# Two GAT layers on one core: the segment maximum over tiles taken wholly on VectorE, and two matmuls in place of three for the first node's factors

## The chip, the core and the metric

One core of a Trainium2 chip runs the whole program in one launch. The metric is device time in microseconds (us); the median of three runs of the kernel before is 3507.98 us, from 3499.1 to 3510.27. Engines are named as the profile names them: PE (TensorE, with PEld for its weight loads), DVE (VectorE), ACT (ScalarE), POOL (GpSimd) and SP (SyncE).

## What is computed

A graph with 6250 nodes of 256 features and 106250 edges sorted by target goes through a convolution layer and then, twice, through a graph attention (GAT) layer with four heads. Only the GAT layer is touched by the change:

```
z  = (x @ W).reshape(n, HEADS, ODIM)
el = sum(z * al, -1);  er = sum(z * ar, -1)
e     = leaky_relu(el[src] + er[dst])
e_max = segment_max(e, dst)
ex    = exp(e - e_max[dst])
alpha = ex / segment_sum(ex, dst)[dst]
out   = segment_sum(z[src] * alpha, dst) + x + b
out   = elu(out)
```

## The kernel before

The front stage normalises the nodes, stores rows and tables, and works out flags of where the target changes between neighbouring edges (`tile_flags`, `run_flags`). Then come the convolution stage and `gat_stage` for layer 0 and layer 1, each an own block of five engine programs that meet by semaphores.

In `gat_stage` the edges are cut into 104 groups of 1024. A group is eight tiles of 128 edges, one edge to a partition. One step `v` treats one group, and four steps are a quad. `all_steps` (L816) runs the quads in a loop and the last quad after it. POOL's only work in a step is eight indirect gathers (L1663), one tile each, from `z_rows` into `zg[v % 4]`. Four of them wait for `half_summed`, the other four for `part_summed`, both of step `v - 4`, and the first for `idx_ready`, the edge sources that ACT stages (L831).

For each group the four heads' scores of a tile are `el + er` (`scores`, L1876, lines L1883 and L1886 on DVE). PE transposes them to lanes by edges (`transpose_scores`, L1696), 36 lanes for four heads and nine entries, eight tiles and one carried from the group before. The maximum over a node's edges is a forward scan and a backward scan along each lane, with the tiles of a lane joined in between:

- `within_tiles` (L1889): two scans over 128 edges that give each tile's end values;
- `line_up` (L1700): PE brings the 36 ends into one row by two matmuls with `perm`; `over_tiles` (L1897): two scans along that row; `hand_back` (L1709): PE puts them back on lanes by two matmuls;
- `into_tiles` (L1904) and `finish_tiles` (L1912): the two scans over 128 edges with those start values, and `fd`, how far the first node's maximum has risen;
- `transpose_max` (L1717) on PE, `differences` (L1920, L1922) on DVE.

After that ACT takes the exponentials (L1609, L1610), DVE scales the even tiles' rows (`scale_even_rows`, L1931, two instructions at L1929) and ACT the odd ones (L1625, sixteen instructions), PE sums a group into its window (`tile_sums` L1730, `window_sums` L1744), and DVE adds the window to the sums in SBUF (`add_window`, L1944). `factors` (L1721) gives the factor by which the sums so far of the group's first node shrink: for each half of the features a matmul, and one for the denominators.

The order of the work is written out by hand in each engine's `step`. DVE's step is L2018 to L2057: `over_tiles(v+1)`, `scale_first(v-1)`, `add_window(v-1)`, `one_hots(v+3)` (three comparisons at L849, L1858, L854), `node_picks(v)` (L861), `into_tiles(v+1)`, `place_er(v+3)` (L1871), `finish_tiles(v+1)`, `scores(v+2)`, `differences(v+1)`, `scale_even_rows(v+1)`, `within_tiles(v+2)`. PE's step is L1805 to L1831, ACT's L1614 to L1639, SP's L1533 to L1549. Once a quad a block of 256 finished nodes is normalised and stored in between: `denominators` (L1952, the reciprocal at L1959), `spread` on PE (L1754, matmuls at L1760), `node_state` (L1961), `clear_sums` (L1972, L1974), `exponential` on ACT, `elu`, `table` or `to_rows`. SP loads the flags of a coming group (`load_seg`, L1497), two DMAs.

Of the kernel before, what the change touches and what calls it, by code (L numbers as in the profile page):

```python
# [20 lines left out]
ACT = mybir.ActivationFunctionType  # L21
# [3 lines left out]
P = 128  # L25
# [28 lines left out]
LANES = HEADS * (G + 1)  # L54
# [17 lines left out]
def allocate(nc, ctx, io):  # L72
# [16 lines left out]
    m.run_flags = dram("run_flags", (NG, 2 * LANES))  # L89
# [26 lines left out]
    m.lane_sel = sb("lane_sel", [LANES, 2 * P + HEADS])  # L116
    m.perm = sb("perm", [LANES, 2 * LANES])
    m.lane_low = sb("lane_low", [LANES, 1])
# [63 lines left out]
def front_stage(nc, m):  # L182
    io = m.io
    V = nc.vector
    with ExitStack() as ctx:
# [48 lines left out]
        flags = part(NG, (G + 1) * (P + 1))  # L234
        whole = part(NG, 2 * G)
        runs = part(NG, 2 * LANES)
# [27 lines left out]
        def _(sp):  # L264
# [41 lines left out]
            def flags_out(h):  # L306
                sp.wait_ge(s_dve, FLAGS_DONE)
                by_head = m.tile_flags.rearrange("(g h e) j -> h g (e j)", h=HEADS, e=G + 1)
# [68 lines left out]
        def _(pool):  # L377
            def counters():
# [6 lines left out]
                nc.gpsimd.memset(runs, LOW)  # L385
                nc.gpsimd.memset(flags, 0.0).then_inc(s_iota, 1)

            def lanes():
                nc.gpsimd.iota(m.drop[:], [[-1, TW]], base=0, channel_multiplier=1, allow_small_or_imprecise_dtypes=True)
                nc.gpsimd.memset(m.perm[:], 0.0)  # L390
                nc.gpsimd.memset(m.lane_sel[:], 0.0)
                nc.gpsimd.memset(m.headsel[:], 0.0).then_inc(s_lanes, 1)
# [4 lines left out]
                fwd, bwd = [m.perm[:, k * LANES:(k + 1) * LANES].rearrange("r (h e) -> r h e", h=HEADS) for k in range(2)]  # L397
                for entries, lane, tiles in ((fwd[:, :, 1:G + 1], 0, G), (fwd[:, :, 0], G, 0),
                                             (bwd[:, :, 0:G], 1, G), (bwd[:, :, G], G, 0)):
                    nc.gpsimd.affine_select(out=entries, in_=entries, compare_op=ALU.not_equal, fill=1.0, base=-lane,  # L400
                                            pattern=[[-(G + 1), HEADS]] + ([[-1, tiles]] if tiles else []),
                                            channel_multiplier=1)
                spread = m.lane_sel[:, 0:2 * P].rearrange("r (h f) -> r h f", h=HEADS)
                nc.gpsimd.affine_select(out=spread, in_=spread, compare_op=ALU.not_equal, fill=1.0, base=0,
                                        pattern=[[-(G + 1), HEADS], [0, HF]], channel_multiplier=1)
                nc.gpsimd.affine_select(out=m.lane_sel[:, 2 * P:], in_=m.lane_sel[:, 2 * P:], compare_op=ALU.not_equal,
                                        fill=1.0, base=0, pattern=[[-(G + 1), HEADS]],
                                        channel_multiplier=1).then_inc(s_lanes, 1)
# [139 lines left out]
        def _(dve):  # L548
# [75 lines left out]
            def lane_places():  # L624
                dve.wait_ge(s_lanes, 2)
                done(V.tensor_reduce(m.lane_low[:], m.perm[:, 0:LANES:G + 1], AX.X, ALU.add))
                V.tensor_scalar(m.lane_low[:], m.lane_low[:], -LOW, LOW, ALU.mult, ALU.add)

# [38 lines left out]
            def edge_flags():  # L667
# [10 lines left out]
                run = runs.rearrange("g (d h e) -> g d h e", d=2, h=HEADS)  # L678
                V.tensor_scalar(run[:, 0, :, 1:G + 1],
                                whole[:, 0:G].rearrange("g (o k) -> g o k", o=1).broadcast_to([NG, HEADS, G]),  # L680
                                LOW, None, ALU.mult)
                done(V.tensor_scalar(run[:, 1, :, 0:G - 1],
                                     whole[:, G + 1:2 * G].rearrange("g (o k) -> g o k", o=1).broadcast_to([NG, HEADS, G - 1]),
# [29 lines left out]
            for n in range(NPB + 3):  # L713
# [17 lines left out]
                elif n == 8:  # L731
                    lane_places()
# [1402 lines left out]
```

## Time and profile before

| what | value |
|---|---|
| runs shown | median 3507.98 us, 3499.1 to 3510.27 |
| the profiled execution's own time | 3508.59 us |
| its span | 3506.8 us |
| PE, DVE, ACT, POOL busy | 83%, 69%, 49%, 74% |
| convolution, layer 0, layer 1 (first gather to the next part's first gather, or to the end) | to 1241, 1241 to 2385, 2385 to 3507 us |

The span runs from the first to the last instruction of the profiled execution. A busy share counts instructions in flight, so an engine that starts a short piece, pauses for its issue and starts the next is shown below 100% although it never waits for anybody. In the views, "issue" is such a pause: time in which the engine waited for nothing that the profile shows. Idle time of an engine that does not set the pace costs nothing.

### The profile page before, as it was taken

To read this page: it belongs to the slowest core of one execution; us is meant where nothing else is said; L and a number is where in the kernel's file an instruction comes from. 1 tells how busy PE (TensorE), PEld (TensorE's weight loads), DVE (VectorE), ACT (ScalarE), POOL (GpSimd) and SP (SyncE) were. 2 spreads that over 40 slices of the span, in tenths; PEclk is the share of its full clock that TensorE was granted. 3 is DMA by queue.
4 is the path that set the end of the run, shared out by engine and by line. 5 is a ranking of instruction groups with operands and counts; after the bars stand their busy time and mean duration, and the time that the engine had idled before them with its cause. 6 is when DMAs were issued, how large, how long until landed. Compare 5 with 4: busy or idle time off the path is not lost. (4 is left out here: it accounts for less than half of the span.)

```text
span 3506.8 us, 79152 instructions
## 1 busy us (share of the span) xinstructions
PE 2909.7 (83%) x20620; PEld 1849.4 (53%) x20621; DVE 2419.5 (69%) x7011; ACT 1731.4 (49%) x6334; POOL 2587.1 (74%) x2630
## 2 busy tenths in 40 slices
PE   7788888888888768888988888885888888888887
PEld 5455555555555535555555555543555555555554
DVE  7677777777777646666666666664666666666666
ACT  5333333333333245655665655554556565555655
POOL 7677777777777567777777777756777777777774
PEclk9798898988988855555555555555555555555555
DMA  7444444444444344444444444434444444444443
GB/s 243 150 127 130 128 127 127 130 127 128 129 130 127 110 112 123 123 123 120 124 127 125 123 120 123 123 95 112 124 123 124 124 123 123 123 126 130 124 123 93
DMA packets 241742, 442.79 MB, mean 126 GB/s; under 512 B 83665, under 2 KB 134933, under 8 KB 241567
## 3 DMA queue, kind: packets, MB, share of 16 engines
q0 software_dynamic: 119808, 334.13, 34.9%
q1 hardware_dynamic: 121887, 108.14, 10.1%
q8 instruction: 17, 0.28, 0.0%
q14 instruction: 30, 0.25, 0.0%
HBM read 381.95 MB, written 60.10 MB: 126 GB/s over the span
## 5 line engine op out<-in xcount | busy, mean ns | idle before, releaser
L1663 POOL DMA_INDIRECT nodes<-z_rows,scratch x1664 | 1673.5, 1006 | 592.2 <-issue 468.4
L1101 POOL DMA_INDIRECT scratch<-h_rows,scratch x832 | 839.6, 1009 | 264.0 <-issue 244.2
L1625 ACT ACTIVATE nodes<-nodes 128x64 f32<-128x64 f32 x3328 | 816.5, 333 | 0.2 <-issue 0.2
L1739 PE MATMUL ge_part<-nodes,scratch 128*32 128x260 f32 x3328 | 448.3, 631 | 84.4 <-ACT nodes L1625 84.4
L1145 PE MATMUL ce_part<-nodes,scratch 128*32 128x128 f32 (+1 forms) x6656 | 317.5, 340 | 76.8 <-DVE nodes L1251 76.4
L1251 DVE TENSOR_TENSOR nodes<-ce_w,scratch 128x768 f32<-128x768 f32 x416 | 377.0, 948 | 0.0
L1125 PE MATMUL ce_w<-fc_sb,scratch 64*128 64x256 f32 x1664 | 273.4, 453 | 96.1 <-ACT scratch L1020 96.1
L1929 DVE TENSOR_TENSOR nodes<-nodes 128x512 f32<-128x512 f32 x416 | 271.2, 694 | 66.5 <-ACT nodes L1609 66.5
L1145 PEld LDWEIGHTS ce_part<-nodes,scratch 128*32 128x32 f32 x6656 | 203.1, 122 | 184.8 <-DVE nodes L1251 92.6
L1125 PEld LDWEIGHTS ce_w<-fc_sb,scratch 64*128 64x128 f32 x1664 | 167.4, 215 | 225.5 <-issue 199.0
L1883 DVE TENSOR_TENSOR scratch<-nodes,ge_er 128x32 f32<-128x32 f32 x208 | 39.5, 190 | 356.5 <-DMA nodes<-z_rows,scratch 353.7
L1630 ACT COPY scratch<-ge_part 128x260 f32<-128x260 f32 x208 | 78.3, 376 | 409.3 <-PE ge_part L1739 406.3
L1059 ACT COPY nodes<-ce_part 128x512 f32<-128x512 f32 x104 | 61.0, 586 | 435.1 <-PE ce_part L1145 435.1
L1749 PE MATMUL ge_sum<-scratch 128*128 128x128 f32 x832 | 247.5, 451 | 0.0
L1685 PE MATMUL ge_hotT<-scratch 128*128 128x4 f32 x416 | 120.0, 359 | 131.5 <-DVE scratch L854 124.7
L1609 ACT ACTIVATE nodes<-scratch 128x32 f32<-128x32 f32 x208 | 53.4, 257 | 348.9 <-DVE scratch L1922 348.7
L1725 PEld LDWEIGHTS ge_sum<-ge_fac,lane_sel 36*128 36x128 f32 x832 | 187.0, 311 | 70.3 <-issue 52.2
L1249 DVE TENSOR_TENSOR nodes<-ce_w,scratch 128x512 f32<-128x512 f32 x208 | 143.3, 689 | 110.4 <-DMA scratch<-h_rows,scratch 99.2
L1692 PE MATMUL ge_er<-scratch 128*128 128x16 f32 x832 | 210.8, 374 | 0.9 <-ACT scratch L1579 0.9
L1725 PE MATMUL ge_sum<-ge_fac,lane_sel 36*128 36x1 f32 x832 | 204.6, 347 | 0.0
L1749 PEld LDWEIGHTS ge_sum<-scratch 128*128 128x128 f32 x832 | 187.7, 314 | 6.5
L1692 PEld LDWEIGHTS ge_er<-scratch 128*128 128x128 f32 x832 | 188.5, 315 | 4.9 <-ACT scratch L1579 1.7
(267 smaller groups left out, 5122.8 us busy)
## 6 DMA issues: line engine op xcount, KB each, us to landing
nodes<-z_rows,scratch POOLq DMA_INDIRECT x1664
nodes<-hT SPq DMA_DIRECT2D x56, 256.0 KB
scratch<-h_rows,scratch POOLq DMA_INDIRECT x832
z_rows<-scratch SPq DMA_DIRECT2D x28, 264.0 KB
z_rows<-nodes SPq DMA_DIRECT2D x28, 264.0 KB
hT<-scratch SPq DMA_DIRECT2D x28, 256.0 KB
hT<-nodes SPq DMA_DIRECT2D x28, 256.0 KB, 3.1
nodes<-x_rows SPq DMA_DIRECT2D x28, 256.0 KB, 3.6
```

Source lines behind the costliest of these rows:

```text
L1101: nc.gpsimd.indirect_dma_start(xg[u][:, i * D:(i + 1) * D], None, m.h_rows, bass.IndirectOffsetOnAxis(ap=idx[r][:, k:k + 1], axis=0)).then ...
L1125: ins = nc.tensor.matmul(ps_w[q][:, 2 * half + a, :, :].rearrange("p k f -> p (k f)"), hidT[u][rows, col:col + P], m.fc1[rows, :], start=T ...
L1145: ins = nc.tensor.matmul(here, hots[u][:, at:at + TW], these, start=(q == 0 and c == 0), stop=(q == 1), skip_group_check=True)
L1249: V.tensor_tensor(out[:, :, 0:8:7, :], w[:, :, 0:2, :], x[:, :, 0:1, :].broadcast_to([P, UNIT, 2, MUL]), ALU.mult)
L1251: ins = V.tensor_tensor(out[:, :, 1 + 3 * k:4 + 3 * k, :], w[:, :, 2 + k:3 + k, :].broadcast_to([P, UNIT, 3, MUL]), x[:, :, 1:4, :], ALU.mult)
L1625: ins = nc.scalar.activation(head_rows(r, k, h), head_rows(r, k, h), ACT.Copy, scale=zg[r][:, at:at + 1])
L1663: nc.gpsimd.indirect_dma_start(zg[r][:, k * ZW:(k + 1) * ZW], None, m.z_rows[layer], bass.IndirectOffsetOnAxis(ap=idx[r][:, k:k + 1], axis ...
L1692: ins = nc.tensor.matmul(ps_er[:, q * W:(q + 1) * W], hotT[:, q * P:(q + 1) * P], er4, start=(q == 0), stop=True, skip_group_check=True)
L1725: nc.tensor.matmul(ps_sum[u][:, FAC + c:FAC + c + 1], m.lane_sel[:, c * P:(c + 1) * P], fac[u][:, :], start=(c == 0), stop=True, skip_grou ...
L1739: ins = nc.tensor.matmul(ps_part[j * TW:(j + 1) * TW, 0:D + HEADS], one_hot(r, k), zg[r][:, k * ZW:k * ZW + D + HEADS], start=(q == 0), st ...
L1749: nc.tensor.matmul(ps_sum[u][:, c * NW:(c + 1) * NW], sums[:, c * P:(c + 1) * P], pick[u], start=False, stop=True, skip_group_check=True)
L1929: return V.tensor_tensor(rows, rows, by.broadcast_to([P, len(range(first, last, 2)), HEADS, HF]), ALU.mult)
```

## The change

The lanes shrink from 36 to 32 (`LANES = HEADS * G`), so that blocks of 32 by 32 can be transposed on DVE. The joining of tiles leaves PE: `line_up` and `hand_back` go, and `over_tiles` becomes a row of small DVE instructions between two block transposes. The value carried from the group before sits in `carry`. The whole maximum of group `v + 2` is taken in step `v`, where before only its first two scans were. `differences` stands at the head of DVE's step; ACT scales a group's odd tiles a step earlier and stages sources after that; PE sums both halves of a group back to back. SP loads flags three groups ahead, after `fd` in place of after the differences. The factors of the two feature halves come from one matmul with two columns, `fac` having a column for each half masked by `fac_mask`. In the front stage the tables `perm` and `lane_low` go and `fac_mask` comes.

```
-LANES = HEADS * (G + 1)
+LANES = HEADS * G
...
@@ SP, load of flags @@
-                if ahead >= 2:
-                    sp.wait_ge(diff_ready, v + 1)
-                    load_seg(v + 2, r % 2)
+                if ahead >= 3:
+                    sp.wait_ge(fd_ready, v + 2)
+                    load_seg(v + 3, 1 - r % 2)
...
@@ ACT, step @@
                 if ahead >= 2:
                     copy_hotT(v + 2)
+                if ahead >= 1:
+                    exponentials(v + 1, (r + 1) % 4, 1 - u)
                 act.wait_ge(part_summed, v + 5)
                 act.wait_ge(summed, v + 1)
                 nc.scalar.copy(sums, ps_part[:, 0:D + HEADS]).then_inc(sums_ready, 1)
                 if ahead >= 1:
+                    scale_odd_rows(v + 1, (r + 1) % 4)
+                if ahead >= 4:
+                    group = stage_sources(nc, act, m, v + 4, idx[r], idx_ready)
...
@@ PE, factors and step @@
-                for c in range(2):
-                    nc.tensor.matmul(ps_sum[u][:, FAC + c:FAC + c + 1], m.lane_sel[:, c * P:(c + 1) * P], fac[u][:, :],
-                                     start=(c == 0), stop=True, skip_group_check=True)
-                nc.tensor.matmul(ps_sum[u][0:HEADS, FAC + 2:FAC + 3], m.lane_sel[:, 2 * P:], fac[u][:, :],
+                nc.tensor.matmul(ps_sum[u][:, FAC:FAC + 2], m.lane_sel[:, 0:P], fac[u][:, 0:2],
+                                 start=True, stop=True, skip_group_check=True)
+                nc.tensor.matmul(ps_sum[u][0:HEADS, FAC + 2:FAC + 3], m.lane_sel[:, P:], fac[u][:, 2:3],
...
                 if ahead >= 1:
-                    line_up(v + 1)
+                    transpose_max(v + 1)
                 tile_sums(v, r, 0).then_inc(half_summed, 1)
-                if ahead >= 1:
-                    hand_back(v + 1)
+                tile_sums(v, r, 1).then_inc(part_summed, 1)
                 if ahead >= 2:
                     spread_er(v + 2)
                 if ahead >= 3:
                     block_er(v + 3, (r + 3) % 4, quad * 16 + (16 if r == 0 else 32))
-                tile_sums(v, r, 1).then_inc(part_summed, 1)
-                if ahead >= 1:
-                    transpose_max(v + 1)
+                factors(v, u)
                 if r == 0:
                     spread(quad)
+                if ahead >= 2:
+                    transpose_scores(v + 2, u)
+                window_sums(v, u)
                 if r >= 2 and layer == 0:
                     table(quad, r - 2)
                 if r == 2 and layer == 1:
                     to_rows(quad)
                 if ahead >= 3:
                     transpose_hot(v + 3, (r + 3) % 4)
-                if ahead >= 2:
-                    transpose_scores(v + 2, u)
-                factors(v, u)
-                window_sums(v, u)
...
@@ DVE, over_tiles @@
+                dve.wait_ge(ends_ready, v + 1)
+                V.transpose(finals, ends[:, P - 1:P - 1 + 2 * LANES]).then_inc(finals_ready, 1)
+                dve.wait_ge(finals_ready, v + 1)
+                entries = finals[0:1, 0:LANES:G]
+                V.scalar_tensor_tensor(entries, carry[u], run[u][:, 2 * LANES:], entries, ALU.add, ALU.max).then_inc(carried, 1)
+                V.tensor_tensor_scan(state[0:1, 3 * LANES - 2:2 * LANES - 1:-1], run[u][:, 2 * LANES - 1:LANES:-1],
+                                     finals[0:1, 2 * LANES - 1:LANES:-1], LOW, ALU.add, ALU.max).then_inc(back_ready, 1)
+                dve.wait_ge(carried, v + 1)
+                V.tensor_tensor_scan(state[0:1, 1:LANES + 1], run[u][:, 0:LANES], finals[0:1, 0:LANES], LOW, ALU.add, ALU.max
+                                     ).then_inc(state_ready, 1)
+                dve.wait_ge(state_ready, v + 1)
+                V.tensor_copy(carry[1 - u], state[0:1, G:LANES + 1:G]).then_inc(kept, 1)
+                dve.wait_ge(back_ready, v + 1)
+                V.memset(state[0:1, 2 * LANES + G - 1:3 * LANES - 1:G], LOW)
+                dve.wait_ge(kept, v + 1)
+                V.tensor_copy(state[0:1, 0:LANES:G], carry[u]).then_inc(placed, 1)
+                dve.wait_ge(placed, v + 1)
+                V.transpose(starts, state).then_inc(init_ready, 1)
...
@@ DVE, step @@
                 if ahead >= 1:
-                    over_tiles(v + 1, 1 - u)
+                    differences(v + 1, 1 - u)
                 scale_first(v - 1, 1 - u, base)
                 add_window(v - 1, 1 - u, base)
+                if r < 3:
+                    slot.base = load_base(dve, m, v)
...
                 node_picks(v, r)
-                if ahead >= 1:
-                    into_tiles(v + 1, 1 - u)
+                if ahead >= 2:
+                    scores(v + 2, (r + 2) % 4, quad * 128 + (128 if r < 2 else 256))
                 if ahead >= 3:
                     place_er(v + 3)
                 if ahead >= 1:
-                    finish_tiles(v + 1, 1 - u)
-                if ahead >= 2:
-                    scores(v + 2, (r + 2) % 4, quad * 128 + (128 if r < 2 else 256))
-                if r < 3:
-                    slot.base = load_base(dve, m, v)
-                if ahead >= 1:
-                    differences(v + 1, 1 - u)
                     scale_even_rows(v + 1, (r + 1) % 4)
                 if ahead >= 2:
-                    within_tiles(v + 2, u, quad * 64 + ((r + 2) // 2 + 1) * 32)
+                    maximum(v + 2, u, quad * 64 + ((r + 2) // 2 + 1) * 32)
```

`maximum` calls `within_tiles`, `over_tiles` and `into_tiles` in turn; the last now holds both full scans, `fd` and what `finish_tiles` did. The copies from `ini` (L1907) and of `start_at` (L1910) go.

## Rows read from the trace of the kernel before

**Rows 1.** The page's head and its part 1: busy us, share, instructions.

```profile
span 3506.8 us, 79152 instructions
...
PE 2909.7 (83%) x20620; PEld 1849.4 (53%) x20621; DVE 2419.5 (69%) x7011; ACT 1731.4 (49%) x6334; POOL 2587.1 (74%) x2630
```

**Rows 2.** The stretches of both layers' gathers, L1663 alone: stretch, us, POOL busy.

```profile
1241.00:2337.50 1096.50, 842.54 (x832) 0.53 0.46 123
2384.00:3469.50 1085.50, 830.95 (x832) 0.50 0.46 124
```

**Rows 3.** Line L1663 in layer 0: duration of one, ns, min/median/max.

```profile
L1663 POOL DMA_INDIRECT nodes<-z_rows,scratch x832: 949/953/1575, 1241.5 to 2336.4; - x167
```

**Rows 4.** POOL's waits in layer 0: us in total, times, longest us.

```profile
POOL nodes L1663 <- issue: 227.4, 746, 0.3
POOL nodes L1663 <- ACT scratch L831: 46.5, 29, 38.0
POOL nodes L1663 <- PE ge_part L1739: 17.4, 57, 0.3
```

**Rows 5.** The timeline of a layer 0 step: start us, us, what, idle before.

```profile
2006.13 0.95 POOL L1663 DMA_INDIRECT nodes<-z_rows,scratch  x1 [0.30 <-issue]
...
2008.90 0.19 DVE L1883 TENSOR_TENSOR scratch<-nodes,ge_er 128x32 f32<-128x32 f32 x1 [2.35 <-DMA nodes<-z_rows,scratch]
...
2009.88 0.21 DVE L1922 TENSOR_TENSOR scratch<-scratch,ge_runs 128x32 f32<-128x32 f32 x1 [0.54 <-issue]
2009.90 0.95 POOL L1663 DMA_INDIRECT nodes<-z_rows,scratch  x1 [0.30 <-issue]
...
2010.41 1.29 DVE L1929 TENSOR_TENSOR nodes<-nodes 128x512 f32<-128x512 f32 x2 [0.32 <-ACT nodes L1609]
...
2011.16 1.37 POOL L1663 DMA_INDIRECT nodes<-z_rows,scratch  x1 [0.30 <-issue]
...
2012.32 3.92 ACT L1625 ACTIVATE nodes<-nodes 128x64 f32<-128x64 f32 x16
...
2014.05 0.15 DVE L849 TENSOR_TENSOR scratch<-scratch 128x8 f32<-128x8 f32 x1
2014.09 1.48 POOL L1663 DMA_INDIRECT nodes<-z_rows,scratch  x1 [0.30 <-issue]
...
2015.57 0.47 DVE L1914 TENSOR_TENSOR_SCAN scratch<-scratch 36x128 f32<-36x128 f32 x1
2015.88 0.95 POOL L1663 DMA_INDIRECT nodes<-z_rows,scratch  x1 [0.30 <-issue]
2016.07 0.21 DVE L1917 SCALAR_TENSOR_TENSOR ge_fd<-scratch 36x1 f32<-36x1 f32 x1
```

**Rows 6.** DVE's waits from 1250 to 2330 us: us in total, times, longest.

```profile
DVE scratch L1883 <- DMA nodes<-z_rows,scratch: 186.8, 93, 7.7
DVE scratch L1900 <- PE ge_runs L1705: 74.5, 75, 2.0
...
DVE nodes L1929 <- ACT nodes L1609: 32.3, 100, 0.3
```

**Rows 7.** Groups by line, 1500 to 2200 us: count, busy us, mean ns.

```profile
L1760 PE MATMUL ge_node<-nodes,headsel 4*128 4x256 f32 x64 | 33.1, 669 | 0.0
L1959 DVE RECIPROCAL nodes<-nodes 4x256 f32<-4x256 f32 x17 | 29.6, 1741 | 0.6
...
L1907 DVE COPY scratch<-ge_runs 36x2 f32<-36x2 f32 x67 | 9.4, 140 | 0.0
```

**Rows 8.** The timeline at the end of layer 0.

```profile
2334.83 0.68 DVE L1974 COPY nodes<-nodes 128x768 f32 x1
2335.06 1.02 POOL L1663 DMA_INDIRECT nodes<-z_rows,scratch  x1 [0.30 <-issue]
...
2340.05 0.19 DVE L1883 TENSOR_TENSOR scratch<-nodes,ge_er 128x32 f32<-128x32 f32 x1 [1.74 <-DMA nodes<-z_rows,scratch]
...
2361.13 0.16 DVE L1940 TENSOR_TENSOR nodes<-nodes,ge_sum 128x2 f32 x1 [6.40 <-PE ge_sum L1751]
```

More of the change, by code:

```diff
@@ L233, in front_stage @@
         line = part(NG, GE + 2, I32)
-        flags = part(NG, (G + 1) * (P + 1))
+        flags = part(NG, G * (P + 1))
         whole = part(NG, 2 * G)
-        runs = part(NG, 2 * LANES)
+        runs = part(NG, 2 * LANES + 1)
         final_i = part(1, QT, I32)
@@ L1416, in gat_stage @@
         seg = [scratch(P + 1, LANES) for u in range(2)]
-        run = [scratch(2 * LANES, 1) for u in range(2)]
-        state = scratch(2 * LANES, 1)
-        ends = scratch(2 * P, LANES)
-        start_at = scratch(1, LANES)
+        run = [scratch(2 * LANES + 1, 1) for u in range(2)]
+        BACK = P - 1 + LANES
+        ends = scratch(BACK + P, LANES)
+        finals = scratch(2 * LANES, LANES)
+        state = scratch(3 * LANES, LANES)
+        starts = scratch(3 * LANES, LANES)
+        carry = [scratch(HEADS, 1) for u in range(2)]
         top = scratch(P, LANES)
@@ L1627, in step @@
                 ins.then_inc(rows_act_ready, 1)
+            exponentials(0, 0, 0)
+            scale_odd_rows(0, 0)
+            def step(quad, r, ahead):
+                v = quad * 4 + r
+                u = r % 2
+                if ahead >= 2:
+                    copy_hotT(v + 2)
+                if ahead >= 1:
+                    exponentials(v + 1, (r + 1) % 4, 1 - u)
                 act.wait_ge(part_summed, v + 5)
@@ L1796, in _ @@
             transpose_scores(0, 0)
-            line_up(0)
-            hand_back(0)
             transpose_max(0)
@@ L1916, in finish_tiles, with maximum @@
                 dve.wait_ge(max_ready, v + 1)
[L1917 to L1918 removed]
+                V.scalar_tensor_tensor(fd[u][:, :], starts[:, 0:1], seg[u][:, 0:1], top[:, 0:1],
+                                       ALU.add, ALU.subtract).then_inc(fd_ready, 1)
+            def maximum(v, u, loaded):
+                within_tiles(v, u, loaded)
+                over_tiles(v, u)
+                into_tiles(v, u)
@@ L1993, in _ @@
             V.memset(ps_sum[1][:], 0.0).then_inc(added, 1)
-            V.memset(start_at, LOW)
-            for u in range(2):
-                V.memset(score[u], LOW)
-                V.memset(diff[u], 0.0)
+            V.memset(ends, 0.0)
+            V.memset(state, LOW)
+            V.memset(carry[0], LOW)
             dve.sem_inc(summed, 1)
```

123 lines of the change are left out of this document (43 added, 80 removed).

## The prediction

> **What bounds the kernel now.** I read the page's head and part 1 first. PE shows 83%, DVE 69%, POOL 74% [rows 1], so by shares PE looks like the limit. The second view, of the gathers alone, says otherwise. Layer 0's 832 gathers take 842.5 of 1096.5 us, layer 1's 831.0 of 1085.5 [rows 2], and the third view, POOL's waits, shows what fills the rest: pauses of at most 0.3 us behind each gather, the same whether "issue", PE or ACT is named, and one wait of 38.0 us at the layer's start [rows 4]. A pause that is never longer than the bare issue is no wait. So POOL runs its gathers back to back from the first to the last, and the two layers last as long as 2 x 832 gathers and two tails. PE and DVE have room: DVE waited 93 times, 186.8 us in all, for a gather to land [rows 6].
>
> The gathers are not all alike. The median is 953 ns, the longest 1575 [rows 3]. Eight of 0.953 + 0.305 are 10.06 us a step; what a step takes above that is (842.54 - 832 x 0.953) / 104 = 0.477 us in layer 0 and (830.95 - 792.90) / 104 = 0.366 us in layer 1 [rows 2, 3]. That is 88 us in all, and it is the only thing in the steps that this change can win or lose. The fourth view, a step's timeline, shows where it comes from [rows 5]. The gather at 2011.16 begins inside the two L1929 (2010.41 to 2011.70) and takes 1.37; the one at 2014.09 begins 0.04 after the one-hot comparisons (L849 and on) and takes 1.48. Those at 2006.13 and 2009.90 begin beside no such instruction and take 0.95, and so does the one at 2015.88 that begins inside the scan L1914. The first is late by 0.42, as if it had begun at 2011.58, 0.12 before the pair's end. So a gather that begins inside a wide DVE instruction with two SBUF inputs is held nearly to that instruction's end. Of one L1929 about 0.53 us are closed in this way (half of 1.29, less 0.12); of the comparisons about 0.57 (0.53 late at 0.04 in).
>
> **The change part by part.**
>
> *PE loses work.* Four matmul calls of `line_up` and `hand_back` and one of `factors` go in each step. POOL never waits for PE [rows 4], so this is worth 0. What hides it is the gathers; if they were faster it would show.
>
> *Moves on ACT, PE and SP.* In the step of rows 5 the last gather of group v+2 begins at 2006.13 and its scores start at S = 2008.90, 2.77 later. Counted from S, group v+3 is gathered from -1.5 to 9.0, so group v+4 needs its released tiles and sources at S + 9.0. Staging the sources now stands behind the sixteen L1625, 3.92 us [rows 5]. ACT starts them after the copy of the sums, at about S - 2 in a plain step and after the quad's `exponential` at S + 4 at worst, and so stages at S + 2 to S + 8. That is before S + 9.0, so 0; with the cover gone, it would cost what it is late. The tiles' release: both halves are summed behind `transpose_max`, about S - 5 to S - 2.5, needed at S + 9.0 and S + 14: 0. The loads of flags keep their number, two a step, wait for `fd` at about S - 5 and are read at S + 12: 0. Queued behind SP's wait are the stores of the quad's block, none of which a gather reads.
>
> *DVE's loop.* What it takes when nothing lands late is the step of 10.54 less the landing wait: per quad 4 x 10.54 - 186.8 / 26 = 35.0 us [rows 2, 6]. Removed per step: the waits before L1900 and L1929, (74.5 + 32.3) / 104 = 1.03, and two small copies of 0.14 [rows 6, 7]. Added: two block transposes, which the trace does not have. The nearest rows are the copy of 36x2, 0.14 [rows 7], from below, and the 0.47 of a scan over 128 columns [rows 5] from above; 64 and 96 columns without a scan's carry are nearer to the copy, so 0.20 each. Five more small instructions (the carried entries, two copies, a memset, and the extra issue between them) at 0.14 are 0.55 to 0.7. And `differences` now follows the maximum across PE: from the end of L1914 to it I take 0.65, less the 0.21 of L1917 beside it [rows 5], 0.45. Sum: -1.03 - 0.28 + 0.40 + 0.60 + 0.45 = +0.14 a step, 0.6 a quad. In a quad's first step `transpose_scores` now stands behind `spread`, which waits for the reciprocal (1.74) and takes 33.1 / 16 = 2.07 [rows 7]; DVE waits about 2 us there for its scores. The loop comes to 35.0 + 0.6 + 2.0 = 37.6 against the gathers' 42.2. DVE still waits for landings in three steps of four, and is about 1 us late in the fourth, which the next step makes good. With both transposes at the scan's 0.47 it is 39.8: still hidden.
>
> *Where the wide instructions fall against the gathers.* This is the term that counts. Before, L1929 came 1.51 us after the scores, behind `differences` and ACT [rows 5]. Now it follows `place_er`: the scores end 0.44 after their start (2009.88 less the 0.54 of idle [rows 5]), `place_er` lets the next start 0.1 later, so L1929 starts at S + 0.55, which is 3.3 us after the last gather began. The gathers that follow begin at 1.26, 2.51, 3.77 and 5.03; the third lies 0.45 inside the first L1929 and is held 0.1. Landings come up to 0.3 later than in this step, and then the third is held up to 0.4. In the late fourth step the next gather falls into the second L1929 and is held about 0.45. I can't place the comparisons better than by chance, as they hang on every instruction ahead. So I take the whole by chance: each closed stretch c costs c x c / 2 per period of 1.26, two L1929 0.22, the comparisons 0.13, together 0.35 a step. Against 0.477 and 0.366 that saves (0.13 + 0.02) x 104 = 15 us. The ends: no L1929 ever in the way, their 0.32 and 0.24 a step gone (two thirds of the excess, as a share of the chance value), -58; one held by a full 0.53 in every step, +52. The block transposes read one tile; if they held gathers as well, each would add 0.20 x 0.20 / 2 / 1.26 = 0.02, for two in 208 steps +7; if not, 0. I take 0, since a one-input copy (L1974, 0.68) held the gather that began inside it by 0.07 only [rows 8].
>
> That row and the Trainium skill differ. "SBUF — State Buffer", Who interferes with whom, has copies in a two-port mode starve descriptor generation, and infers that a `tensor_tensor` does not. By that rule the place of L1929 would be free and the time would not move. The trace speaks for the opposite on both counts, so the rule keeps a part of the second rival's chance only.
>
> *Start and tails.* Layer 0's tail runs from the last scores (2340.05) to the last window's addition (2361.13) [rows 8]. Step by step with the durations above it shortens by some 2 us, as `table` no longer stands ahead of the last window, and layer 1's, which has no `table`, grows by about 1. The front stage loses a few fills. Together -1, between -5 and +4.
>
> **Sum.** 3508.6 (the profiled execution's own time, 0.6 above the median of the runs) - 15 - 1 = 3493.
>
> **The rivals.**
>
> *Nothing moves.* The gathers stay the limit and the wide instructions meet as many of them as before. For it: the instructions that hold them stay, and layer 1 already stands at chance (0.366 against 0.35). The time is 3508, between 3498 and 3518.
>
> *A worse meeting, slower.* `place_er` waits for `block_er(v+3)`, which PE reaches only behind both `tile_sums` and `spread_er`. The point from which it decides: if L1929 starts more than 0.25 us later than S + 0.55, the third gather is held by more than the chance value; at 0.4 later it is held by the full 0.53 in every step that waits for a landing, three of four. That makes 0.40 + 0.13 + a quarter of 0.45 = 0.64 a step, and (0.64 - 0.42) x 208 = +46: 3554. In a part of the steps it gives 3520 to 3535. Against it: `block_er` needs only the comparisons, some 2 us earlier.
>
> *DVE becomes the bound, slower.* The chain of small instructions, each waiting for the one before, would have to be 4.6 us a quad (1.15 a step) longer than taken. Beyond that each us per quad costs 52 us: 3560 at one us. Against it: DVE's waits of before, 7.2 us a quad [rows 6].
>
> **How the numbers follow.** The forecast with its saving of more than 10 us gets 0.48, no move 0.28, a worse meeting 0.17, DVE as the bound 0.07. Within 0.3%, 10.5 us, is about what a measurement of this kernel can't tell from no change. Faster 0.48, same 0.28, slower 0.24. The range reaches from 3460, most of the way to the end where L1929 meets no gather, to 3530, a worse meeting in half of the steps; beyond it lie full meetings and DVE as the bound, some 0.15 together, and the far end below.
>
> **What would show it.** Right: POOL's longest wait in the steps stays 0.3; the gathers' median stays 953 and their busy time falls from 842.5 and 831.0 to about 829 in both layers; L1929 starts about 0.55 behind L1883; DVE still waits at L1883 for landings. PE's busy time falls and nothing comes of it. Wrong: POOL waiting longer than 0.3 for ACT's L831 or PE; no DVE wait left at L1883; gathers that are held by the small instructions or the block transposes; or a busy time of L1663 that rises, by which the meeting was worse.

## The result and the profile after

The changed kernel takes 3459.62 us, median of 6 runs (3457.44 to 3462.74); the kernel before, in as many runs beside it, 3502.51 (3499.1 to 3510.27). The ratio is 0.9876, 95% interval 0.9863 to 0.9889: faster by 1.2%. The forecast was 3493, range 3460 to 3530. The direction was right; the gain was 43 us where some 15 were forecast, just outside the range. The profiled execution of after took 3455.89 us, below its median, and that of before 3508.59, above its own; between these two lie 52.7 us.

First the head and part 1 of the page of after, to be read against [rows 1]:

```profile
span 3454.0 us, 75446 instructions
...
PE 2569.5 (74%) x18540; PEld 1656.6 (48%) x18541; DVE 2602.6 (75%) x7838; ACT 1712.1 (50%) x6334; POOL 2540.4 (74%) x2628
```

PE lost 340 us of work and DVE gained 183. Neither number is the gain. The stretches of the gathers (now L1666) of both layers, as in [rows 2]: stretch, us, POOL busy.

```profile
1233.00:2311.70 1078.70, 824.89 (x832) 0.59 0.46 125
2355.00:3417.90 1062.90, 809.19 (x832) 0.51 0.46 127
```

Busy time fell by 17.7 and 21.8 us. What is left of a stretch when the gathers' busy time is taken off stayed: 1096.50 - 842.54 = 254.0 before and 1078.70 - 824.89 = 253.8 now in layer 0, 254.6 and 253.7 in layer 1. So the pauses between gathers did not change; the gathers themselves became shorter. Line L1666 in layer 0 and POOL's waits there, as in [rows 3, 4]:

```profile
L1666 POOL DMA_INDIRECT nodes<-z_rows,scratch x832: 949/953/1409, 1233.4 to 2310.6; - x167
```

```profile
POOL nodes L1666 <- issue: 234.4, 769, 0.3
POOL nodes L1666 <- ACT scratch L825: 56.2, 63, 37.3
```

The median gather is still 953 ns, so the gain sits in the long ones. Beyond 0.953 us each, the gathers of layer 0 took 824.89 - 832 x 0.953 = 32.0 us (0.308 a step; 49.6 before), those of layer 1 16.3 (0.157 a step; 38.1 before). I call this **held time**. POOL waits for nobody in the steps, and the 37.3 is the layer's start. Now a step that waited for its landing, and a late one behind it, on the timeline of after, as in [rows 5]:

```profile
2002.44 0.19 DVE L1862 TENSOR_TENSOR scratch<-nodes,ge_er 128x32 f32<-128x32 f32 x1 [2.78 <-DMA nodes<-z_rows,scratch]
...
2002.85 1.29 DVE L1922 TENSOR_TENSOR nodes<-nodes 128x512 f32<-128x512 f32 x2
...
2003.41 0.95 POOL L1666 DMA_INDIRECT nodes<-z_rows,scratch  x1 [0.30 <-issue]
...
2013.82 0.17 DVE L1862 TENSOR_TENSOR scratch<-nodes,ge_er 128x32 f32<-128x32 f32 x1
...
2014.44 0.17 DVE L1850 TENSOR_TENSOR scratch<-quarters,ge_hotT 128x16 f32<-128x16 f32 x1 [0.21 <-PE ge_hotT L1688]
2014.56 1.29 DVE L1922 TENSOR_TENSOR nodes<-nodes 128x512 f32<-128x512 f32 x2
2014.82 1.25 POOL L1666 DMA_INDIRECT nodes<-z_rows,scratch  x1 [0.30 <-issue]
```

The wide pair is L1922 now (L1929 before). At 2003.41 a gather begins 0.56 into it, in the open end of its first instruction, and takes 0.95; at 2014.82 one begins 0.26 into it and takes 1.25. In the second step `place_er` (L1850) waited 0.21 for PE and the pair came later. Booked by the VectorE instruction in which each gather began, the held time reads as follows; 7.4 of the 18.0 us in the second row are of 12 gathers that began 0.03 to 0.06 ahead of the comparisons.

| held time, us | layer 0 before | layer 0 after | layer 1 before | layer 1 after |
|---|---|---|---|---|
| the wide pair | 30.4 | 24.2 | 24.9 | 10.3 |
| the three comparisons | 18.0 | 4.4 | 12.1 | 6.4 |
| the block's copy (L1974, now L1967) | under 0.5 | 3.5 | none | none |
| all | 49.6 | 32.0 | 38.1 | 16.3 |

Two of DVE's waits in layer 0 of after, as in [rows 6]:

```profile
DVE scratch L1862 <- DMA nodes<-z_rows,scratch: 85.4, 28, 7.7
...
DVE scratch L1850 <- PE ge_hotT L1688: 9.3, 48, 0.2
```

DVE waits for a landing 28 times in place of 93 and is closer to being the bound than the prediction had it, but POOL's waits show that it isn't.

### The profile page after: what moved, and what is told of

Its sections match the earlier page's. It is cut to its first block and busy times, and to the rows that moved or that the text cites. A ratio compares the mean times of both kernels' runs of the same rounds, so it can differ in the third digit from the quotient of the medians.

```text
span 3454.0 us, 75446 instructions
## 1 busy us (share of the span) xinstructions
PE 2569.5 (74%) x18540; PEld 1656.6 (48%) x18541; DVE 2602.6 (75%) x7838; ACT 1712.1 (50%) x6334; POOL 2540.4 (74%) x2628
## 3 DMA queue, kind: packets, MB, share of 16 engines
q1 hardware_dynamic: 121887, 107.49, 10.3%
## 5 line engine op out<-in xcount | busy, mean ns | idle before, releaser
L1666 POOL DMA_INDIRECT nodes<-z_rows,scratch x1664 | 1634.1, 982 | 587.6 <-issue 472.1
L1724 PE MATMUL ge_part<-nodes,scratch 128*32 128x260 f32 x3328 | 373.8, 593 | 0.4
L1139 PE MATMUL ce_part<-nodes,scratch 128*32 128x128 f32 (+1 forms) x6656 | 316.0, 338 | 73.2 <-DVE nodes L1245 72.8
L1688 PE MATMUL ge_hotT<-scratch 128*128 128x4 f32 x416 | 115.1, 347 | 252.6 <-DVE scratch L848 252.5
L1922 DVE TENSOR_TENSOR nodes<-nodes 128x512 f32<-128x512 f32 x416 | 268.8, 688 | 0.0
L1705 PE MATMUL ge_runs<-ident,scratch 32*128 32x32 f32 x208 | 57.9, 278 | 254.4 <-DVE scratch L1902 254.2
L1695 PEld LDWEIGHTS ge_er<-scratch 128*128 128x128 f32 x832 | 171.4, 289 | 155.5 <-issue 126.4
L1688 PEld LDWEIGHTS ge_hotT<-scratch 128*128 128x128 f32 x416 | 100.2, 299 | 265.1 <-issue 240.9
L1734 PE MATMUL ge_sum<-scratch 128*128 128x128 f32 x832 | 226.7, 428 | 0.1
L1577 ACT COPY scratch<-ge_hotT 128x256 f32<-128x256 f32 x208 | 76.5, 368 | 284.2 <-PE ge_hotT L1680 284.2
L1734 PEld LDWEIGHTS ge_sum<-scratch 128*128 128x128 f32 x832 | 195.6, 325 | 3.4 <-issue 0.2
L1695 PE MATMUL ge_er<-scratch 128*128 128x16 f32 x832 | 193.2, 351 | 3.6 <-ACT scratch L1577 2.9
L1705 PEld LDWEIGHTS ge_runs<-ident,scratch 32*128 32x128 f32 x208 | 36.1, 174 | 329.1 <-issue 329.1
```

Of the source, the lines that this page charges most:

```text
L1139: ins = nc.tensor.matmul(here, hots[u][:, at:at + TW], these, start=(q == 0 and c == 0), stop=(q == 1), skip_group_check=True)
L1666: nc.gpsimd.indirect_dma_start(zg[r][:, k * ZW:(k + 1) * ZW], None, m.z_rows[layer], bass.IndirectOffsetOnAxis(ap=idx[r][:, k:k + 1], axis ...
L1688: nc.tensor.matmul(ps_er4, selT, erw[r], start=True, stop=True).then_inc(er4_ps, 1)
L1695: ins = nc.tensor.matmul(ps_er[:, q * W:(q + 1) * W], hotT[:, q * P:(q + 1) * P], er4, start=(q == 0), stop=True, skip_group_check=True)
L1724: ins = nc.tensor.matmul(ps_part[j * TW:(j + 1) * TW, 0:D + HEADS], one_hot(r, k), zg[r][:, k * ZW:k * ZW + D + HEADS], start=(q == 0), st ...
L1734: nc.tensor.matmul(ps_sum[u][:, c * NW:(c + 1) * NW], sums[:, c * P:(c + 1) * P], pick[u], start=False, stop=True, skip_group_check=True)
```

## The experiments

All were made on the two kernels shown. Beside each median stands its ratio to runs of the kernel before on the same chip, with its interval. Held time is the gathers' busy time of both layers less 1664 x 0.953 = 1585.8 us. The chips differ: on them the kernel before took 3502 to 3512 us, so runs of different chips are compared by the ratio. The last column shows that nothing else moves much.

| run | median us | ratio | profiled span | gathers busy | held | span less busy |
|---|---|---|---|---|---|---|
| before | 3502.51 | 1 | 3506.8 | 1673.5 | 87.7 | 1833.3 |
| after | 3459.62 | 0.9876 (0.9863 to 0.9889) | 3454.0 | 1634.1 | 48.3 | 1819.9 |
| b_shift_small | 3525.2 | 1.0065 (1.0044 to 1.0086) | 3512.6 | 1687.0 | 101.2 | 1825.6 |
| b_shift_110 | 3514.2 | 1.0028 (1.0018 to 1.0038) | 3512.2 | 1682.6 | 96.8 | 1829.6 |
| b_shift_230 | 3488.14 | 0.9960 (0.9946 to 0.9974) | 3485.6 | 1656.5 | 70.7 | 1829.1 |
| b_shift_large | 3569.18 | 1.0192 (1.0171 to 1.0213) | 3565.3 | 1734.4 | 148.6 | 1830.9 |
| a_shift_400 | 3516.89 | 1.0040 (1.0022 to 1.0057) | 3514.8 | 1690.8 | 105.0 | 1824.0 |
| b_ex_psum | 3467.83 | 0.9899 (0.9881 to 0.9918) | 3465.5 | 1641.8 | 56.0 | 1823.7 |
| a_ex_psum | 3443.57 | 0.9823 (0.9804 to 0.9843) | 3452.7 | 1626.1 | 40.3 | 1826.6 |
| b_all_psum | 3440.56 | 0.9792 (0.9774 to 0.9809) | 3439.8 | 1595.2 | 9.4 | 1844.6 |
| a_all_psum | 3420.56 | 0.9736 (0.9719 to 0.9753) | 3414.0 | 1595.0 | 9.2 | 1819.0 |
| b_ex_two | 3455.86, one run | | 3453.9 | 1624.2 | 38.4 | 1829.7 |
| b_ex_copy | 3442.77, one run | | 3440.9 | 1610.7 | 24.9 | 1830.2 |
| a_three_factors | 3467.73 | 0.9865 (0.9845 to 0.9884) | 3468.7 | 1639.5 | 53.7 | 1829.2 |
| a_all_same | 3414.85 | 0.9745 (0.9729 to 0.9761) | 3415.3 | 1590.3 | 4.5 | 1825.0 |
| a_all_pe2 | 3423.97 | 0.9776 (0.976 to 0.9792) | 3419.9 | 1593.4 | 7.6 | 1826.5 |
| a_all_pe | 3424.99 | 0.9770 (0.9743 to 0.9797) | 3425.6 | 1592.8 | 7.0 | 1832.8 |
| a_pe | 3470.88 | 0.9906 (0.9879 to 0.9933) | 3462.9 | 1639.6 | 53.8 | 1823.3 |
| after_same | 3458.73 | 0.9869 (0.9853 to 0.9886) | 3463.8 | 1633.9 | 48.1 | 1829.9 |
| a_pe2 | 3464.33 | 0.9893 (0.9875 to 0.9912) | 3462.3 | 1638.6 | 52.8 | 1823.7 |

**Shifting the wide pair in the kernel before.** An idle memset stands ahead of the pair; 4, 110, 230 or 640 columns move it by some 0.01, 0.12, 0.25 and 0.67 us. The work of the change is not in these kernels.

```
+        junk = part(4)          # 110, 230, 640
...
                 dve.wait_ge(ex_ready, v * 2 + 1)
+                V.memset(junk, 0.0)
                 scale_rows(r, 0, NB)
```

b_shift_small: 

> The kernel before, with one memset of 4 columns more on DVE right before the two L1929 of each step (about 0.1 us later). Theory of meetings (a gather that begins inside a wide DVE instruction with two SBUF inputs is held to nearly its end): in the trace of before the next gather begins 0.60 to 0.72 us after the first L1929 in most steps, just inside the second; 0.1 us later it falls into the open 0.1 us between the two. Shifting every L1929 of that trace by 0.1 us lowers the hold from 0.33 to 0.08 us a step in layer 0 and from 0.23 to 0.11 in layer 1: 25 to 38 us faster than before, about 3465 to 3478, with no work taken from any engine. Rival (the change is faster because PE and DVE no longer wait for each other): no change, 3500 to 3506.

b_shift_large: 

> The kernel before, with a memset of 640 columns on DVE before the two L1929 (about 0.6 us later). Theory of meetings: shifted by 0.6 us the same trace gives holds of 0.38 and 0.31 us a step against 0.33 and 0.23, so 5 to 15 us slower than before, 3507 to 3518, while DVE has 1.7 us a step to spare. Rival of relief: the same as before or slower by what DVE lacks; if DVE has the room, 3500 to 3506.

b_shift_110: 

> The kernel before with a memset of 110 columns before the two L1929. The 4 columns of the earlier run moved the start of L1929 by 0.012 us and not by 0.1, as the memset ran in the shadow of the wait; 640 columns moved it by 0.67, so 110 give 0.12. Theory of meetings, from the trace of before with only L1929 shifted by 0.12: holds of 0.08 and 0.11 us a step against 0.33 and 0.23, 35 us faster; but the earlier runs showed that the comparisons and the landings settle anew, which this doesn't hold fixed, so anything from 40 us faster to 20 us slower is within it. What it must give: the change in time is that of the gathers' busy time, to 10 us, and POOL waits for nobody. Rival of relief: no change.

b_shift_230: 

> The kernel before with a memset of 230 columns, 0.25 us. From the trace of before with L1929 alone shifted: 0.12 and 0.18 a step, 27 us faster; the same reserve, and the same bond of the time to the gathers' busy time. Rival of relief: no change.

The two first missed: 3525.2 and 3569.18. The smallest shift put the time up by over 20 us although the pair moved by 0.01: the pair's own held time did not grow (51.7 us of both layers with the memset's, 55.3 before), and the comparisons' in layer 0 rose from 18 to 32. The steps settle in another place against the gathers each time, which my static sum of positions could not follow. b_shift_230 shows the other sign: more idle work on DVE, 17 us faster. Both later runs kept the bond that was asked of them: b_shift_110 is 9.4 us slower with 9.1 us more busy time of the gathers, b_shift_230 16.7 faster with 17.0 less. The large one has a second cause that I had not reckoned with. Its timeline, DVE's lines and then POOL's:

```profile
1501.03 0.59 DVE L1934 MEMSET nodes<- 128x640 f32 x1 [0.49 <-ACT ge_fac L1611]
...
1501.54 1.22 DVE L1930 TENSOR_TENSOR nodes<-nodes 128x512 f32<-128x512 f32 x2
...
1501.42 1.56 POOL L1664 DMA_INDIRECT nodes<-z_rows,scratch  x1 [0.30 <-issue]
```

This gather begins inside the memset, 0.12 ahead of the pair, and is late by 0.61, to 0.49 into the pair's first instruction. All 54 gathers that began 0.1 to 0.45 us into such a memset went the same way; they took 1.50 to 1.81 us. So the memset holds as well, and it lengthened the closed stretch that it was meant only to move. Of the 148.6 us held, 41.2 are of the 68 gathers that began in it ahead of the pair, and 13.1 of 12 more that began 0.05 to 0.12 ahead of it and took 2.00 to 2.07. The three wide shifts therefore don't tell a shift from a longer closed stretch; b_shift_small does.

**The same in the kernel after,** with 400 columns.

a_shift_400: 

> The changed kernel with a memset of 400 columns before its two wide multiplications, 0.42 us later. From its trace with these alone shifted: 0.28 and 0.32 us a step against 0.21 and 0.08, 32 us slower, 3480 to 3500, though DVE still waits for landings. Rival (the order of the work is what gained): 3460 to 3465.

It missed on the other side, 3516.89, for the reason just given (47.0 of its 105.0 us held are of the 77 gathers that began in the memset ahead of the pair). The run still says one thing: with all of the change in the kernel and POOL's waits as short as ever (0.3 us at most), the whole gain is gone when the gathers are held more.

**Taking one SBUF input from the wide pair.** ACT writes the exponentials to PSUM as well, and the pair reads its factors there.

```
+        ps_ex = ps_runs[:, 320:320 + TR].rearrange("p (k h) -> p k h", h=HEADS)
...
+                nc.scalar.activation(ps_ex, lanes(diff[u]), ACT.Exp)
...
-                by = by_tile[:, :, D:D + HEADS].rearrange("p k (h o) -> p k h o", o=1)
+                by = ps_ex[:, first:last:2].rearrange("p k (h o) -> p k h o", o=1)
```

b_ex_psum: 

> The kernel before, with the exponentials written by ACT a second time, into PSUM, and read from there by L1929, which then has one SBUF input. Theory of meetings: the 55 us of holds that begin inside L1929 in the trace of before go, the holds by the one-hot comparisons (33 us) stay and may shift by some 10: 3440 to 3460, as fast as the changed kernel or faster, though nothing of the change is in it. ACT gains 0.26 us a step ahead of L1929. Rival: no change, or slower by ACT's instruction.

a_ex_psum: 

> The changed kernel with the same edit. Theory of meetings: the 34 us of holds inside L1922 (the same line there) go: 3420 to 3435; the gathers' mean falls from 982 ns to about 962. Rival: no change, 3460.

The pair's held time is gone (0.2 us a layer in b_ex_psum, from 30.4 and 24.9), although the instruction takes as long as before (0.682 us). Both times came out 8 to 9 us above the range expected, since the comparisons were met more often: 20 and 32 us in b_ex_psum, from 18.0 and 12.1. In a_ex_psum 6.5 us more are of a scan with two SBUF inputs (L1904): the 53 gathers that began 0.13 to 0.23 into it took 1.02 to 1.11, those from 0.3 on 0.97 at most.

**One SBUF input for the two wide comparisons as well.** Their constants are copied once into spare PSUM columns, and read there. The small comparison and the scan keep two.

```
+        ps_cols, ps_drop = [[ps_sum[u][:, at:at + TW] for u in range(2)] for at in (400, 448)]
...
-                                 m.drop[:, :].rearrange("p (o n) -> p o n", o=1).broadcast_to([P, NB, TW]),
+                                 ps_drop[side].rearrange("p (o n) -> p o n", o=1).broadcast_to([P, NB, TW]),
...
-                one_hots_of(V, m, hot[r], rel).then_inc(hot_ready, 1)
+                one_hots_of(V, m, hot[r], rel, ps_cols[side]).then_inc(hot_ready, 1)
```

a_all_psum: 

> The changed kernel with the exponentials read from PSUM by the wide scaling and, beside that, the two constant tables of the one-hot comparisons (cols, drop) kept in PSUM, so that no wide DVE instruction of a GAT step reads two SBUF tiles. Theory of meetings: what is left of the gathers' excess is the small comparison L843, the scan with two SBUF inputs and the copy of clear_sums, some 5 us in layer 0 and 3 in layer 1, against 32 and 16 in the changed kernel: about 3459.6 - 40 = 3415 to 3425. Rival (the change's gain is relief of PE and DVE): 3460.

b_all_psum: 

> The kernel before with the same two edits and nothing of the change. Theory of meetings: with no meetings left in either, the two kernels differ only by the ends of the layers, some 5 to 12 us, so 3422 to 3435; that difference is what the change is worth by itself. Rival of relief: the distance of 43 us between before and changed stays.

The stretches of the gathers in a_all_psum (busy time 797 us in both layers, where 832 x 0.953 is 792.9), and a gather that begins 0.13 into the pair, now L1926, and takes 0.96:

```profile
1232.00:2282.50 1050.50, 797.21 (x832) 0.58 0.47 128
2326.00:3377.20 1051.20, 797.83 (x832) 0.51 0.47 128
```

```profile
1912.52 1.28 DVE L1926 TENSOR_TENSOR nodes<-nodes,ge_runs 128x512 f32<-128x512 f32 x2
1912.65 0.96 POOL L1670 DMA_INDIRECT nodes<-z_rows,scratch  x1 [0.30 <-ACT scratch L825]
```

This is the fastest version found: on one chip, side by side, it took 3414.85 (a_all_same) and after 3458.73 (after_same), 44 us. The median gather took 0.957 in a_all_psum and b_all_psum, so 6.7 of their 9 us in the table are no hold; a_all_same shows 4.5. With the holds gone in both, the old and the new order are 20 us apart: less than the 43 of the change, more than the 5 to 12 expected. The wait of POOL from the last gather of layer 0 to the first of layer 1 carries 14 us of it. It was 47.7 us in before and 43.7 in after; in b_all_psum it is

```profile
POOL nodes L1667 <- ACT scratch L831: 57.6, 1, 57.6
```

and in a_all_psum 43.8. In layer 0 POOL's pauses are 2.2 us longer in b_all_psum, where four of them, for PE's tile sums (L1743), last 0.8 to 0.9 in place of 0.3, and the end of layer 1 is 1.5 longer. This fits other engines of the old order falling behind once the gathers are not held; which of them sets the gap between the layers is not shown.

**An idle instruction beside the gathers,** in b_ex_psum, behind the pair: a multiplication of 512 columns with two SBUF inputs, or a copy of as many. One run each.

```
+                V.tensor_tensor(junk, junk_in, junk_in, ALU.mult)     # b_ex_two
+                V.tensor_copy(junk, junk_in)                          # b_ex_copy
```

b_ex_two: 

> The kernel before with the exponentials in PSUM, and behind the scaling one idle multiplication of 512 columns with two SBUF inputs on DVE in each step. Theory of meetings: the gathers that begin inside it are held until about 0.1 us before its end, on the mean 0.1 to 0.3 us a step, so 10 to 60 us more than the kernel without it (3467.8). Rival (the rule that such an instruction leaves descriptor generation alone): 3468, and the gathers that begin inside it take 0.95.

b_ex_copy: 

> The kernel before with the exponentials in PSUM and an idle copy of 512 columns from SBUF to SBUF behind the scaling in each step. The idle multiplication in the same place held the gathers that began 0.2 us into it to 1.24 us. If copies hold as multiplications do (as the convolution's copy L1287 of 1024 columns seems to, 1.36 at 0.1 us in), the gathers that begin in its first 0.3 us take 1.0 to 1.3; if only two SBUF inputs hold (as I read L1974 in the prediction), they take 0.95 to 1.1.

The times, 3455.86 and 3442.77, came out below b_ex_psum, as the comparisons settled elsewhere once more; a time can't price one instruction here. The timelines can. b_ex_two:

```profile
1899.80 0.69 DVE L1939 TENSOR_TENSOR nodes<-nodes 128x512 f32<-128x512 f32 x1
...
1900.12 1.20 POOL L1667 DMA_INDIRECT nodes<-z_rows,scratch  x1 [0.30 <-issue]
```

b_ex_copy:

```profile
1907.49 0.42 DVE L1939 COPY nodes<-nodes 128x512 f32<-128x512 f32 x1
...
1907.54 1.19 POOL L1667 DMA_INDIRECT nodes<-z_rows,scratch  x1 [0.30 <-issue]
```

Beside the multiplication, gathers that begin 0.2 to 0.3 us into it take 1.24, at 0.4 to 0.5 they take 1.06, from 0.6 on 0.956: it holds them until some 0.53 of its 0.69. The 10 that begin within 0.03 of its start still take 0.956. The copy holds those that begin 0.05 to 0.1 into it (1.18 in the mean of 7) and no longer those at 0.28 to 0.33 (0.953, 22 of them).

**Three factor matmuls put back** into the kernel after.

```
+                for c in range(2):
+                    nc.tensor.matmul(ps_sum[u][:, FAC + c:FAC + c + 1], m.lane_sel[:, c * P:(c + 1) * P], fac[u][:, 2:3],
+                                     start=(c == 0), stop=True, skip_group_check=True)
```

a_three_factors: 

> The changed kernel with the three matmuls of factors again (the masks stay unused). Theory of meetings: PE is waited for by no gather, so the time stays within what shifted meetings give, 3450 to 3475. Rival (PE's load matters): about 0.5 us a step of PE time comes back, up to 100 us slower.

3467.73, on a chip where the kernel before took 3511.53: by the ratios, 0.9865 and 0.9876 with intervals that overlap, it can't be told from after. Its gathers are held 5.4 us more. POOL's longest pause in the steps stays 0.3.

**Four idle matmuls put back on PE** between the two halves of the tile sums, in a_all_psum and in after.

```
                 tile_sums(v, r, 0).then_inc(half_summed, 1)
+                for k in range(2):
+                    nc.tensor.matmul(ps_part[0:1, 300 + k * LANES:300 + (k + 1) * LANES], m.ident[0:LANES, k:k + 1],
+                                     m.ident[0:LANES, 0:LANES], start=False, stop=True, skip_group_check=True)
+                for k in range(2):
+                    nc.tensor.matmul(ps_part[0:LANES, 400 + k:401 + k], m.ident[0:1, 0:LANES], m.ident[0:1, 0:1],
+                                     start=False, stop=True, skip_group_check=True)
                 tile_sums(v, r, 1).then_inc(part_summed, 1)
```

a_all_pe: 

> The version without wide two-SBUF-input instructions on VectorE, with four idle matmuls a step put back on TensorE between the two halves of the tile sums (the shapes of the joining that the change took away, about 0.9 us a step by the rows of before). Theory (the gathers set the time, the relief of TensorE is hidden): the gathers' busy time stays at about 797 us in each layer and the time between 3417 and 3427, as TensorE does nothing that a gather waits for; a few us may come back at the layers' ends. Rival (the work taken off TensorE is part of the gain, or of the 20 us that lie between the old and the new order once nothing is held): the time moves by 10 to 20 us, towards 3440, with waits of the gathers for TensorE or a longer gap between the layers.

a_pe: 

> The kernel after with the same four idle matmuls a step. Theory: TensorE's work itself is hidden, and the time goes with the gathers' busy time alone: stretch less busy stays between 253 and 256 us in both layers. Since the order of events within a step may settle otherwise, the time is between 3450 and 3490, by the busy time. Rival (the relief of TensorE is worth something by itself): the time rises by 10 us or more while the gathers' busy time stays at 825 and 809 us.

In these two the idle matmuls carried the start flag (`start=True`), and the program's output changed with it, so they stand beside the others only for their times. Both were then run as shown above, adding into spare columns, beside the kernels without them:

a_all_pe2: 

> The four idle matmuls a step again, now adding into their spare columns, so that the tile sums stay whole, and beside a run of the version without them on the same chip. Theory: gathers' busy time near 797 us a layer in both, the time within 5 us of the version without. Rival: 10 to 20 us longer, with the same busy time of the gathers.

a_all_same: 

> The version without wide two-SBUF-input instructions, unchanged, beside the one with the idle matmuls: 3415 to 3425.

a_pe2: 

> The kernel after with the four idle matmuls, adding into their spare columns. Theory: the difference to the kernel after is the difference of the gathers' busy time, to 5 us. Rival: 10 us or more beyond it.

after_same: 

> The kernel after, unchanged, on the same chip as the one with the idle matmuls: 3455 to 3465.

In after it is 3464.33 against 3458.73, 5.6 us with ranges that overlap (3461.69 to 3470.99, 3454.56 to 3465.75), and 4.7 of it is busy time of the gathers. With no gather held it is 9.1 us (3423.97 against 3414.85), between the 5 of the theory and the 10 of the rival; 3.1 are busy time of the gathers, the rest is not located, as the profiled executions differ by 4.6 in all. POOL's waits for PE in layer 0 of a_all_pe2:

```profile
POOL nodes L1670 <- PE ge_part L1728: 1.2, 4, 0.3
```

So the work on PE is nearly hidden: some 5 to 9 us for the four calls, none of it as a wait for PE in the steps beyond the usual 0.3.

## Why the prediction was right in direction and wrong in size

**What bounds the kernel: right.** POOL's gathers run back to back in every run (inside the layers only b_all_psum, a_all_pe and a_all_pe2 have pauses over 0.32 us, seven in all, the longest 1.2), and span less busy time lies between 1819 and 1833 us in all of them but b_all_psum, while the busy time goes from 1590 to 1734.

**PE, ACT and SP at nothing: right within what can be told.** The 340 us less on PE ended no wait of POOL. Put back, the joining's four calls cost about 5 us in this kernel, most of it in held gathers.

**DVE's loop: hidden, as forecast, but dearer.** The block transposes took 0.233 and 0.267, not 0.20 (L1879, L1895), and the entries' instruction 0.215, not 0.14 (L1882). DVE waited for a landing in 28 of layer 0's 104 steps, where three of four were forecast. That the transposes hold no gather was taken from too little, and came true: in a_all_same the 74 gathers that began inside one took 0.96 at most.

**"Where the wide instructions fall against the gathers": this step failed.** It took the meetings by chance, 0.35 us a step in both layers, 72.8 us held in 208 steps. Measured: 0.308 and 0.157, 48.3 us. The 24.5 us between are two thirds of the 36.7 by which the sum missed the profiled execution. By part: the comparisons were put at 0.13 a step and cost 0.04 and 0.06; the pair was put at 0.22 and cost 0.23 in layer 0, as by chance, but 0.10 in layer 1. The pair was forecast at 0.55 after the scores. It starts 0.41 after them in the first step of the timeline above, which waited for its landing, and 0.74 in the second, and these are the only two places: in both layers the steps go early, late, late, early, quad after quad up to the last, the early ones 0.33 to 0.49 after the scores, the late ones 0.74 or more. In the late ones `place_er` waits some 0.2 for PE's `block_er` (L1688; 101 waits in 208 steps), which the prediction set aside because `block_er` needs only the comparisons. These later steps hold 18.6 us of layer 0's 24.2 and 1.9 of layer 1's. So the 0.23 that agrees with chance in layer 0 does so by luck, and in part the direction is luck too: the saving was forecast as 13 us in layer 0 and 2 in layer 1, and came as 17.7 and 21.8. A second profiled execution of after shows 31.7 and 16.4 us held: where a kernel settles is its own, and repeats, so it is no mean over chances.

**Start and tails: mis-sized.** They were put at -1. The spans differ by 13.4 us outside the layers' gathers. Of this, 4.0 are the gap between the layers (48.7 to 44.7, first gather of layer 1 less last of layer 0; 45.1 in the second execution), 1.3 the end of layer 1, forecast as 1 longer. The convolution's gathers are 5.7 shorter in this pair with the same code. In the second execution of after the first gather of layer 0 comes 1131.4 us after the first of the convolution, and 1124.5 in the first: a spread between executions, no effect of the change.

**The readings of the copy [rows 8] and the scan [rows 5] were wrong.** I took from one gather each that a copy hardly holds and a scan doesn't. In after the same copy held 24 gathers, which began 0.14 to 0.15 into it, by 3.5 us, and the idle copy shows why: it closes only its first part, to some 0.3. The scan of a_ex_psum is the same case; the gather of [rows 5] began 0.31 into it. The Trainium skill, "SBUF — State Buffer", Who interferes with whom, has copies in a two-port mode block GpSimd for the whole instruction: that they hold is borne out, but the idle copy let go at 0.3 of its 0.42. It also says that a VectorE instruction with two SBUF inputs contends with a GpSimd instruction that reads SBUF, and one with a single SBUF input outside the two-port modes doesn't: 4.5 us held in a_all_same, where 48.1 were held in after_same, agree, though the memsets above, which read nothing, held as well. Its inference that a `tensor_tensor` leaves descriptor generation alone, for which the prediction kept a part of the chance of "nothing moves" (there called the second rival), does not hold for these gathers.

**The rivals.** "Nothing moves" falls with the ratio. The "worse meeting" did not come as a loss in after, although what it rests on, `place_er` waiting for `block_er`, is there in half of the steps: with 0.19 more than the forecast 0.55 it stays below the 0.25 from which that rival reckoned. DVE as the bound did not come.

**What stays open.** Why the new order settles where 39 us less are held, and not where chance would have it, isn't settled, nor which of the moves in the change brings it: no run undoes the order of DVE's or ACT's work alone. The same two places of the pair hold 24.2 us in layer 0 and 10.3 in layer 1. A shift of 0.01 us in the old order moved 20 us, so it can't be read from positions in one trace. Of the 20 us between b_all_psum and a_all_psum some 18 are placed, 14 of them in a gap whose cause is open.

## What to carry to other kernels

Where one engine's queue runs back to back, subtract its pauses and its median instruction and ask what lengthens the rest: here 88 of 1674 us, which no busy share showed. A change to other engines then works through where their instructions fall, and that is a range with both signs, not a sum; make the meetings harmless instead, here by moving one input of each wide VectorE instruction to PSUM (3459 to 3415 us on one chip). Test a shift with an instruction that has been shown not to hold the queue itself.

## What the runs showed of the hardware

- A memset of 640, 400 or 230 f32 columns on DVE (0.592, 0.392, 0.250 us) holds an indirect gather that begins inside it, and the wide pair behind it goes on holding: in the largest, gathers that began 0.1 to 0.45 in took 1.50 to 1.81 us (all 54), and 12 of the 16 that began 0.05 to 0.13 ahead of it took 2.00 to 2.07.
- A multiplication of 512 columns with two SBUF inputs holds gathers that begin 0.05 us or more inside it until some 0.53 of its 0.69 us; a gather that began ahead of it is not touched (0.956 in 26 cases that began up to 0.1 ahead). Ahead of the memset above and of the comparisons of before (12 gathers that began 0.03 to 0.06 ahead of these took 1.55 to 1.58) it is otherwise.
- A copy of 512 columns (0.42 us) holds gathers until some 0.3, a scan of 128 columns with two SBUF inputs until about as long; block transposes of 32x64 and 32x96 hold none (0.96 at most in 74 cases).
- Adding 0.25 us of idle work a step to an engine that is not the bound made the kernel before 0.4% faster, and 0.01 us made it 0.65% slower.
